# Last stage of a four-stage block: input maximum and input rounding moved to second place in a group's instruction order

**Trace summary.** One profiled execution on the slowest core, in us unless ns is written; L12 is line 12 of the kernel. 1 busy time (PEld: TensorE's weight loads), 2 busy tenths in 40 slices (PEclk: granted clock), 3 DMA queues, 4 the chain that ended last, 5 costly groups with the idle time before them and its releaser, 6 DMA issues. The chain is left out here.

```text
span 712.7 us, 21703 instructions
## 1 busy us (share of the span) xinstructions
PE 573.4 (80%) x7334; PEld 408.2 (57%) x7334; DVE 570.3 (80%) x2027; ACT 505.1 (71%) x844; POOL 426.0 (60%) x682
## 2 busy tenths in 40 slices
PE   3467759999999998579999898899998656666665
PEld 2466624444444444368888787798887634444443
DVE  5889857788888886469999799879997668788884
ACT  4256566777777776578888588778885377777775
POOL 5223215454535455788888587868871267777774
PEclk9789969999999999869999899979998857776667
DMA  9812120000000000000000010000000001111101
GB/s 268 269 45 74 30 60 1 1 2 1 0 0 0 0 0 1 16 17 17 18 17 21 15 32 17 18 17 4 2 3 3 1 1 31 31 35 33 35 29 45
DMA packets 33165, 21.59 MB, mean 30 GB/s; under 512 B 1730, under 2 KB 30914, under 8 KB 33091
## 3 DMA queue, kind: packets, MB, share of 16 engines
q1 hardware_dynamic: 31216, 19.50, 9.4%
q10 hardware_dynamic: 1874, 1.06, 0.5%
HBM read 16.36 MB, written 4.19 MB: 29 GB/s over the span
## 5 line engine op out<-in xcount | busy, mean ns | idle before, releaser
L698 ACT ACTIVATE n<-X,nbias,rstd 128x128 f32 (+1 forms) x256 | 105.3, 485 | 57.4 <-POOL nbias L548 57.2
L932 PE MATMUL ps<-convT,vT 128*128 128x512 f16 x576 | 137.0, 383 | 1.3 <-ACT vT L727 1.3
L1038 PE MATMUL ps<-vx,pT 128*128 128x96 f32 x1024 | 136.1, 289 | 0.0
L1038 PEld LDWEIGHTS ps<-vx,pT 128*128 128x128 f32 x1024 | 125.5, 200 | 2.7
L428 DVE TENSOR_REDUCE habs<-h 128x1 f32<-128x512 f32 x128 | 85.8, 680 | 26.7 <-ACT h L738 20.3
L546 POOL TENSOR_TENSOR rstd<-veps,mhalf 128x4 f32<-128x4 f32 x64 | 64.7, 1012 | 70.2 <-DVE veps L359 60.2
L955 PE MATMUL ps<-wT,hqT 128*128 128x128 f16 x512 | 60.2, 251 | 53.2 <-ACT hqT L744 53.2
L579 POOL TENSOR_SCALAR hq<-h,hs 128x512 f16<-128x512 f32 x128 | 88.6, 692 | 10.1
L801 ACT COPY qqT<-ps 128x1024 f16<-128x1024 f16 (+1 forms) x66 | 65.0, 984 | 38.2 <-PE ps L980 36.7
L744 ACT ACTIVATE hqT<-ps 128x512 f16<-128x512 f16 x128 | 76.1, 594 | 19.6 <-PE ps L946 17.0
L955 PEld LDWEIGHTS ps<-wT,hqT 128*128 128x128 f16 x512 | 34.6, 109 | 94.9 <-ACT hqT L744 78.8
(11 more groups left out here) (105 smaller groups left out, 1153.0 us busy)
## 6 DMA issues: line engine op xcount, KB each, us to landing
ctxb<-in_ctx SPq DMA_DIRECT2D x32, 256.0 KB, 2.9
out<-X SPq DMA_DIRECT2D x16, 256.0 KB, 2.3
wall<-in_L_ffn_w ACTq DMA_DIRECT2D x4, 256.0 KB
qp<-in_operand_pads SPq DMA_DIRECT2D x8, 128.0 KB, 4.3
kp<-in_operand_pads SPq DMA_DIRECT2D x8, 128.0 KB, 3.3
X<-in_x SPq DMA_DIRECT2D x1, 512.0 KB, 4.9
tables<-in_rope_tables SPq DMA_DIRECT2D x1, 321.0 KB, 5.3
pad<-in_operand_pads SPq DMA_DIRECT2D x1, 288.0 KB, 16.7
```

What stands on the lines that cost most here:

```text
L698: o = S.activation(n[:, p, t, :], xt_(i, t), ACT.Identity, bias=nbias[:, t:t + 1], scale=rstd[:, t:t + 1])
L932: T_.matmul(hid, vT[:, p, tap, vh, 2 * t:2 * t + 2, :].rearrange("p b q -> p (b q)"), convT[:, wh, tap, :], start=first_mm, stop=False)
L1038: o = T_.matmul(ps[:, 6 + k, q * VW:q * VW + AVN], pT[:, k, at:at + P], vx[:, p, t, q * VW:q * VW + AVN], start=True, stop=True)
```

**Starting point.**

- time, median of 3 runs: 711.88 us (711.21 to 713.86)
- the profiled execution: 714.51 us, span 712.7 us
- busy over the span: PE 573.4, DVE 570.3, ACT 505.1, POOL 426.0 us
- busy in 600 to 620 us (stage D): PE 13.41, DVE 16.54, ACT 15.76, POOL 15.20 of 20 us
- granted TensorE clock in 600 to 620 us: 0.68 of full speed
- DVE in 570 to 690 us, idle before the input maximum L397: 15.0 us over 14
- POOL in 570 to 690 us, idle before L568 (start of the input rounding): 17.3 us over 14

**Computes.**

```python
x = x + xattn0(layernorm(x), ctx)          # stage A
x = x + ffn0(layernorm(x), w1, conv, w2)   # stage B
x = x + xattn1(layernorm(x), ctx)          # stage C
x = x + ffn1(layernorm(x), w1, w2)         # stage D, the last

def quant_act(x):      # per row of 128 (input) or of 512 (hidden)
    scale = 127.0 / clip(max(abs(x), axis=-1), 1e-5)
    return clip(round(x * scale), -128, 127) / scale

def ffn1(x, w1, w2):   # x is 8192 rows of 128; w1 and w2 are rounded to -1, 0, 1 times one scale
    h = gelu(quant_act(x) @ quant_weight(w1).T)      # hidden width 512
    return quant_act(h) @ quant_weight(w2).T
```

**Patch.** In stage D, DVE takes the maximum of hidden tile 0 first, then the input maximum and scale of group i+1, then hidden tile 1 (and with it the scales of tiles 0 and 1), the layer-norm sums of group i+2, the residual of group i-2, and tiles 2 and 3. POOL rounds hidden tile 0 first, then the input of group i+1, then tile 1, power, tiles 2 and 3. `hr` gets four buffers instead of two. ACT and PE keep their orders, and stages A to C keep theirs.

```diff
--- before.py
+++ after.py
@@ -156,7 +156,7 @@
         habs = sb("habs", [P, G])
         hinv = sb("hinv", [P, G])
         hs = sb("hs", [P, G])
-        hr = sb("hr", [P, 2 * G])
+        hr = sb("hr", [P, CBUF * G])
 
         ra = sb("ra", [P, G, D])
         rb = sb("rb", [P, G, D])
@@ -443,18 +443,35 @@
                     elif t % 2:
                         hid_scale(i, t - 1, 2)
 
-                def add_out(i, p):
+                def add_out(i, p, c):
 
                     v.wait_ge(w["o_done"], i + 1)
                     for t in range(G):
                         xt = xt_(i, t)
-                        o = V.scalar_tensor_tensor(xt, ps[:, 4 + p, t * D:(t + 1) * D], hr[:, G * p + t:G * p + t + 1], xt, ALU.mult, ALU.add)
+                        o = V.scalar_tensor_tensor(xt, ps[:, 4 + p, t * D:(t + 1) * D], hr[:, G * c + t:G * c + t + 1], xt, ALU.mult, ALU.add)
                     o.then_inc(x_done[s], 1)
+
+                def body_d(i, c):
+                    p = c % 2
+                    if there(i):
+                        hid(i, 0)
+                    if there(i + 1):
+                        in_abs(i + 1, 1 - p)
+                        scale_in(i + 1, 1 - p)
+                    if there(i):
+                        hid(i, 1)
+                    if there(i + 2):
+                        ln_stats(s, i + 2)
+                    if there(i - 2):
+                        add_out(i - 2, p, (c - 2) % CBUF)
+                    if there(i):
+                        hid(i, 2)
+                        hid(i, 3)
 
                 def body(i, c):
                     p = c % 2
                     if there(i - 2):
-                        add_out(i - 2, p)
+                        add_out(i - 2, p, (c - 2) % CBUF)
                     if there(i + 1):
                         in_abs(i + 1, 1 - p)
                         scale_in(i + 1, 1 - p)
@@ -470,7 +487,7 @@
                     if there(i):
                         hid(i, 3)
 
-                return body
+                return body_d if s == "D" else body
 
             def c_stage():
                 def evac_k(T, u):
@@ -570,13 +587,27 @@
                         o = POOL.tensor_scalar(vhl[:, 0, t, :], n[:, p, t, :], qs[:, t:t + 1], HALF_MAGIC, ALU.mult, ALU.add)
                     o.then_inc(w["front"], 1)
 
-                def quant(i, t, p):
+                def quant(i, t, c):
 
                     T = 4 * i + t
                     g.wait_ge(w["h_scale"], T + 1)
                     wait(g, w["h_tr"], T - 3)
-                    POOL.tensor_tensor(hr[:, G * p + t:G * p + t + 1], hinv[:, t:t + 1], wscale[:, m2:m2 + 1], ALU.mult)
+                    POOL.tensor_tensor(hr[:, G * c + t:G * c + t + 1], hinv[:, t:t + 1], wscale[:, m2:m2 + 1], ALU.mult)
                     POOL.tensor_scalar(hq[:, t, :], h[:, t, :], hs[:, t:t + 1], HALF_MAGIC, ALU.mult, ALU.add).then_inc(w["h_q"], 1)
+
+                def body_d(i, c):
+                    p = c % 2
+                    if there(i):
+                        quant(i, 0, c)
+                    if there(i + 1):
+                        quant_in(i + 1, 1 - p)
+                    if there(i):
+                        quant(i, 1, c)
+                    if there(i + 2):
+                        power(s, i + 2)
+                    if there(i):
+                        quant(i, 2, c)
+                        quant(i, 3, c)
 
                 def body(i, c):
                     p = c % 2
@@ -586,16 +617,16 @@
                         else:
                             quant_in(i + 1, 1 - p)
                     if there(i):
-                        quant(i, 0, p)
-                    if there(i):
-                        quant(i, 1, p)
+                        quant(i, 0, c)
+                    if there(i):
+                        quant(i, 1, c)
                     if there(i + 2):
                         power(s, i + 2)
                     if there(i):
-                        quant(i, 2, p)
-                        quant(i, 3, p)
-
-                return body
+                        quant(i, 2, c)
+                        quant(i, 3, c)
+
+                return body_d if s == "D" else body
 
             def c_stage():
                 def rope(i, src, cos, sin):
```

**After the run.** Run time went up by 5.6%.

| | before | with the change |
|---|---|---|
| median | 712.19 us (711.21 to 713.86, 4 runs) | 752.64 us (751.74 to 753.54, 4 runs) |
| ratio | | 1.0565, 95% interval 1.0539 to 1.0592 |
| the profiled execution, its span | 714.51 us, 712.7 us | 753.39 us, 751.6 us |
| busy over the span: DVE, ACT, POOL | 570.3, 505.1, 426.0 us | 571.7, 505.6, 426.4 us |
| PE busy over the span, its matmuls, mean granted clock | 573.4 us, 7334, 0.883 | 581.7 us, 7334, 0.843 |

A forecast was written before the change was run, and what follows sets the result against it. The prediction took a loop through ACT, DVE and POOL to bound stage D, with no engine full. It added 31.5 us for 14 turns and 3 for the last groups to 711.9: 746 us, 8 times in 10 between 739 and 751.

The forecast's parts named there:

- the loop: Stage D, layer norm to layer norm through ACT, DVE and POOL: 10.9 us a group, against 8.6.
- 14 x 2.25 = 31.5 us: Stage D, layer norm of group 1 to that of group 15: 14 turns, each 2.25 us longer, 31.5 us.
- its two pieces: Additions to stage D's turn: input maximum slips about 1.2 us; input rounding waits about 1.0 us more for scales.
- its rounded totals: Stage D's turn summed from rounded steps: 10.9 us with the change, against 8.6 before.
- First piece: DVE in stage D: input maximum waits for tile 0's Gelu (0.54 us) and maximum (0.64), slipping about 1.2 us.
- Second piece: POOL in stage D: input rounding also waits for tile 1's maximum (0.64) and two scale steps (0.48), about 1.0 us.
- The forecast's terms up to there: Layer norm's end to POOL's start: Gelu 0.6, maximum 0.65, input 1.15, tile 1 0.65, scales 0.5, then 0.1 us.
- What was said to cost nothing: DVE's moved sums and residual in stage D are off the loop; the four buffers release nothing that waits.
- an estimated 3 us for the last groups: End of stage D: the later input rounding delays tile 3 as well, an estimated 3 us.

**Why the direction and the loop were right, and the range was missed.**

Forecast were 746 us, between 739 and 751; measured were 752.64 and, in a second session, 751.85 us.

**The main cause.** The change lengthens a loop through three engines that sets the pace of stage D, the last stage, while no engine there is full: ACT's layer norm, DVE's input maximum and scale, POOL's roundings and power, and the next layer norm. A turn, one group of four tiles, grew from 8.60 to 10.84 us, and 14 turns carry 31.5 of the 38.9 us between the traces. The forecast said 10.9 us against 8.6 and 14 x 2.25 = 31.5 us; the loop, its terms and their count were right (the 2.25 lies between the 2.2 of its two pieces and the 2.3 of its rounded totals).

**First piece, tile 0 ahead of the input maximum.** Forecast: the input maximum slips by 1.2 us, since ACT makes tile 0's Gelu only after the layer norm. The trace has 1.20 us. With DVE's new order alone and POOL's old one, a turn took 9.73 us (1.13 more than before) and the kernel 735.75 against 713.24 us.

**Second piece, POOL's first rounding waits for a pair of scales.** Forecast: about 1.0 us more, for tile 1's maximum and the two scale steps. With the change POOL starts 3.63 us after the layer norm's end: 1.20 for tile 0, then 2.43 for the input, tile 1, the scales and the handover. The forecast's terms up to there add to 3.65. With POOL's new order alone and DVE's old one a turn took 10.49 us and the kernel 746.02 us. The two orders alone add 1.13 and 1.89 us to a turn, together 2.25: they overlap, since tile 0's maximum lies in the wait in both. With the change whole but each tile's scale made at once, the turn fell to 9.43 us and the kernel to 730.57 us; that shows the wait for the pair, worth 1.41 us a turn here.

**What was said to cost nothing cost nothing.** With only the sums ahead of the residual and the four buffers, the kernel took 714.03 against 713.24 us, ratio 1.0014 (0.9994 to 1.0035), and a turn 8.59 us.

**The step that failed: the sum had a term too few, and the range too little room for what differs between launches.** The forecast added 31.5 us for the 14 turns and an estimated 3 us for the last groups to 711.9 us, and nothing for the first group. There the table load of the Gelu (1.28 us) stands ahead of tile 0's Gelu, and the way from the first to the second input maximum of the stage grew from 6.89 to 9.49 us: 2.6 us, in both traces of the changed kernel. The 3 us of the last groups were too many: the rounding of the last input ends 5.4 us after its maximum, where it ended after 3.3, so 2.1 us come from the order. With 2.6 in and 2.1 for 3 the change costs 36.2 us, and the sum goes from 746.4 to about 748 us. From the 714.42 us of the kernel before in the second session, 36.2 us more are 750.6, against 751.85 measured.

The other 4.5 us up to 752.64 had no term. In the traces 3.0 of them lie ahead of stage D; 1.6 are the distances of the two profiled launches from their medians. In seven traces of kernels that do the same work up to there, stage D began between 563.6 and 568.3 us; with the change it began 3.0 us later than before in one trace and 0.6 in the other. Between 280 and 330 us the granted clock was 0.73 to 0.80 in the three traces that began stage D by 565.9 us, and 0.69 in the four later ones; that this clock is the cause is an inference. From the end of the last input's rounding to the end the changed kernel took 16.7 us in one trace, at the full clock for the most part, and 19.5 us in the other at 0.50; before, it took 17.0. So the part behind the last input maximum grew by 1.8 us in one and by 4.7 in the other. The range had 5 us above the forecast for all this, and it was too narrow.

The Trainium skill ("TensorE: Matmul & The Clock Gate", Part 1) says that the clock has two levels, 1.2 and 2.4 GHz, by how busy PE has been. The traces fit the two levels: behind the last input maximum the granted mean was 0.50 (1.2 GHz throughout) in two of seven launches and 0.68 to 0.78 in the others, and four second products took 0.61 us at the lower level and 0.40 at the higher.

**What stays open.** The medians of change and kernel before differ by 40.5 us in the first session and by 37.4 in the second. The first group and the 14 turns give 34.1 and 34.2 us, and the last input's rounding 2.1. Why PE's clock came out lower in some launches, and whether a less busy stage D draws it lower in its last part (0.75 before; 0.77, 0.50 with the change), isn't settled by seven traces. That the three stages ahead of the change run no slower with it is likely and not shown: the kernel before has one trace. And with the change ACT's copy ahead of the layer norm ends at 650.65 us, when POOL's bias lets the layer norm start at 650.61; so a second way, from the input rounding through PE and the Gelu of tile 3 to that copy, is about as long, and what a quicker POOL alone would give back no run shows.

**What to carry to other kernels.**

Where no engine is full, find the loop: follow what releases the first instruction of a group through the engines until it comes back, and add up the pieces. An instruction put ahead of one in the loop costs its own time plus the wait for its input, if that input is made after the loop's own event. Work that stands ahead of a wait in the loop and is shorter than it costs nothing to move, as the residual here; and where two results are released together, the second one's time counts for the first. Sum the first and last groups on their own: a table load that is hidden before a change can stand bare after it, and the last groups end in a chain of their own.

**What the runs showed of the hardware.**

- The same instructions took the same time wherever they stood: the input maximum 0.68 to 0.69 us, the rounding of a tile 0.69, the power 1.01. On DVE, ACT and POOL the whole 40 us is waiting.
- From the end of a DVE instruction to the POOL instruction it releases 0.16 us pass (644.87 to 645.03). The Trainium skill ("Perfetto Trace Analysis", the table of a DVE or ACT instruction under "Per-instruction lifecycle") puts the passing on of a semaphore behind the end that the profiler reports; the gap in the trace agrees with that.
- Launches of one kernel differ by over 2 us with the granted clock. The changed kernel began stage D at 568.2 us with a clock of 0.69 between 280 and 330 us, and at 565.9 us with 0.73 there. Its last part took 22.1 us at 0.77 and 24.9 us at 0.50, as a tile of copy, product and transpose took 1.31 us at the full clock and 1.72 us at half.
- The loop through ACT, DVE and POOL doesn't feel that clock: one turn took 10.86 us at 0.50 and 10.87 us at 0.69.
